# Seeding one head's mask in PSUM with a ScalarE copy instead of a TensorE product, in graph attention on eight cores

## The chip, the cores and the metric

The kernel runs on one Trainium2 chip, on all 8 NeuronCores, with the same program on each. Each core takes two of the 16 batch elements, and nothing passes between the cores. The metric is the device time of the slowest core in microseconds (us), lower is better.

## The reference, cut to what matters

```python
h = maximum(layernorm(x, axis=-1), 0.0)              # x (16, 512, 512)
q, k, v = heads(h @ Wq + bq), heads(h @ Wk + bk), heads(h @ Wv + bv)   # 16 heads of 32
scores = einsum('bhqd,bhkd->bhqk', q, k) / sqrt(32)
scores = where(adj[:, None] == 0, -inf, scores)      # adj (16, 512, 512), one mask for all heads
attn = softmax(scores, axis=-1)
out = merge_heads(einsum('bhqk,bhkd->bhqd', attn, v))
return x + (out @ Wo + bo)
```

Everything is float32. The mask is the same for all 16 heads of a batch element, and 0/1 numbers `adj` decide it.

## The kernel before

**Tiling.** A batch element has 512 rows, in T = 4 tiles of P = 128, and 16 heads in G = 4 groups of HG = 4. A core so has 2 x 4 = 8 groups, numbered u = 0 to 7 here. In a group the keys go tile by tile, s = 0 to 3, and I call group u with key tile s the slot (u,s). There are 32 slots. In a slot each of the four heads j = 0 to 3 has one score tile, 128 keys by 512 queries, in one of two PSUM banks: heads 0 and 2 in `score_bank[0]`, heads 1 and 3 in `score_bank[1]`.

**A score (`score`, lines 1014 and 1015).** The tile is made by two TensorE products that add up in the bank. The first (L1014) multiplies the identity with the mask tile `mask_k`, both bf16, 128x512; it opens the accumulation (`start=True`). The second (L1015) multiplies the stacked keys with the stacked queries, 98 rows deep, in float32 bits. Before a score, TensorE waits for `exp_done`, until ScalarE has read the same bank two scores earlier. Then ScalarE takes the exponential of the bank into `probs` (`exponential`, L651) and raises `exp_done`.

**What else runs.** In the order that `steps_of` gives, and which all engines follow, TensorE has between the scores: the products for the maxima of the next group's scores (L991, called x below, which VectorE reduces with the mask at L775; there are three banks for them, so TensorE waits for `max_done`), the projections of later groups and of the output (L937, 12 products for each item q, k, v, w or o), transposes (h, b, and m, the maxima's; L962, L967, L970), the product of the probabilities with v of the slot before (`values`, L1039, after the fourth score, in the last group after the second), and once in a group the sums (L1048). GpSimd adds up `probs` into `prob_sum` (`add_tiles`, L517 and L524) and takes part in a Newton step for the reciprocal of the sums with VectorE (`correct`, L808). SyncE's queue moves the split keys and queries to the stacks (`stack`, L390: 12 DMAs after each k item, and two more for the maxima's rows, L399, after each m item).

**The order around the fourth score.** A long slot has an item between its scores 1 and 2; its steps are for instance `S0 x S1 x | k0 x k1 x k2 hi S2 x lo S3 x x`. A short slot has none: `S0 x S1 x | S2 x S3 x`, or with the maxima `S0 m hi lo S1 | S2 S3`. Short in this sense are (0,2), (0,3), (2,2), (2,3), (5,2), (6,0) and all four of group 7; (1,2) and (1,3) have only transposes (h) there. In ScalarE's order the exponential of head 1 is followed, by the slot, by the item's evacuation, by `sums_log` (slot 1 of a group), or at once by the exponential of head 2.

Of the kernel before, what the change touches and what calls it, by code (L numbers as in the profile page):

```python
# [33 lines left out]
DH = 32  # L34
HG = P // DH
# [36 lines left out]
MAX_SHARE = [5, 7, 4, 0]  # L72
MAX_FIRST = [0, 5, 12, 16]
MAX_BANKS = 3
PARTS = 3


# [4 lines left out]
MASKED_LATER = [[()] * 4] * 8  # L82
# [44 lines left out]
def steps_of(items, s, later):  # L127
# [6 lines left out]
    def product():  # L134
        return [("max", products.pop(0))] if products else []

    def whole(it):
        return [("part", (it, part)) for part in range(PARTS)] + [("hi", it), ("lo", it)]

    parts = range(PARTS)  # L140
    steps = []
    if s == 0 and rest:

        steps = [("part", (rest[0], 0))] + product()
        parts = range(1, PARTS)
    steps += [("score", 0)] + [step for it in light for step in whole(it)] + product()
# [5 lines left out]
    if rest:  # L152
        it = rest.pop(0)
        for part in parts:
            steps += [("part", (it, part))] + (product() if part < PARTS - 1 else [])
        steps += [("hi", it)]
# [11 lines left out]
def build_kernel(nc, x, adj, Wq, bq, Wk, bk, Wv, bv, Wo, bo, out):  # L168
    B, S, D = x.shape
    T = S // P  # L170
# [5 lines left out]
    SCORES = HG * T  # L176
# [30 lines left out]
    with ExitStack() as ctx:  # L207
        def sb(name, shape, dt):
            return ctx.enter_context(nc.sbuf_tensor(name, shape, dt))

        def bank(name):
            return ctx.enter_context(nc.psum_tensor(name, [P, 512], F32))

        def sem(name):
            return ctx.enter_context(nc.semaphore(name))
# [6 lines left out]
        k_stack, q_stack = stacks[:, :, 0, :, :], stacks[:, :, 1, :, :]  # L222
# [10 lines left out]
        mask_k = sb("mask_k", [P, T, S], BF16)  # L233
# [30 lines left out]
        work = [bank("work0"), bank("work1")]  # L264
        max_bank = [bank(f"max{n}") for n in range(MAX_BANKS)]
        score_bank = [bank("score0"), bank("score1")]
# [16 lines left out]
        work_full, hi_ready, split_ready = map(sem, ["work_full", "hi_ready", "split_ready"])  # L283
        v_ready, mask_k_ready, out_ready = map(sem, ["v_ready", "mask_k_ready", "out_ready"])
        passed = sem("passed")
        max_full, max_done = map(sem, ["max_full", "max_done"])
        score_full, exp_done, value_done = map(sem, ["score_full", "exp_done", "value_done"])
        add_done, vector_add_done, later_masked = map(sem, ["add_done", "vector_add_done", "later_masked"])
# [5 lines left out]
        def wait(eng, s, value):  # L294

            if value > 0:
                eng.wait_ge(s, value)
# [19 lines left out]
        def max_bank_of(phase, g, n):  # L317

            return max_bank[(phase + g + n) % MAX_BANKS]

        def tile_and_head(u, n):

            return (n % T, n // T) if u == 0 else (n // HG, n % HG)
# [9 lines left out]
        def prologue_bank(n):  # L333
            return prologue_banks[n % len(prologue_banks)]

        def prologue_emptied(n):

            kind = PROLOGUE[n]
            for kinds, signal in (("vw", v_ready), ("b", mask_k_ready), ("hqkm", split_ready)):
                if kind in kinds:  # L340
                    return signal, sum(k in kinds for k in PROLOGUE[:n + 1])
# [230 lines left out]
        def _(act):  # L572
# [67 lines left out]
            def exponential(b, g, s, j):  # L640
                u = b * G + g
                if j == 0:

                    wait(act, value_done, u * T + (s - 1))

                if s == 1 and j in VECTOR_ADDS:
                    wait(act, vector_add_done, (u - 1) * len(VECTOR_ADDS) + VECTOR_ADDS.index(j) + 1)
                elif u < B * G - 1 or s < 2:
                    wait(act, add_done, u * ADDS + {0: 5 + j - ADDS, 1: 9 + j - ADDS, 2: j + 1, 3: j + 1}[s])
                act.wait_ge(score_full, u * SCORES + (s * HG + j + 1))  # L650
                act.activation(probs[:, s % 2, j, :], score_bank[j % 2][:, :], ACT.Exp,  # L651
                               scale=SCALE).then_inc(exp_done, 1)

            def copy_values(u, g):

                act.wait_ge(value_done, u * T + T)
                wait(act, attn_ready, u - 1)
                act.activation(attn[:, g % 2, :], value_bank[:, :], ACT.Copy, scale=-1.0).then_inc(value_copied, 1)
# [31 lines left out]
            for b, _ in batches():  # L690
                first = b == 0
                for g in range(4):
                    for s in range(4):
                        u = b * G + g
# [23 lines left out]
            u = B * G - 1  # L718
# [211 lines left out]
        def _(pe):  # L930
            def project(to, pairs, part):

                parts_ = range(PARTS) if part is None else (part,)
                size = len(pairs) // PARTS
                for n, (lhs, rhs) in enumerate(pairs):
# [46 lines left out]
            def maximum(u, phase, g, n):  # L982
# [4 lines left out]
                if u > 0 and n == 0:  # L987
                    pe.wait_ge(stack_in, u * (STACK_DMAS * DMA))
                wait(pe, max_done, u * MAXIMA + (n + 1 - MAX_BANKS))
                t, j = tile_and_head(u, n)  # L990
# [3 lines left out]
            def score(b, g, s, j, slot):  # L994

                u = b * G + g
                if (u, s, j) == (1, 0, 0):

                    pe.wait_ge(stack_ones, STACK_SLOTS - 1)
                if j == 0 and s == 0:  # L1000

                    pe.wait_ge(rows_in, (u + 1) * (2 * DMA))
                if j == 0 and g == 0:

                    pe.wait_ge(mask_k_ready, b * T + (s + 1))
                if u == 0 and s == 0 and j < 2:

                    used = [n for n in range(len(PROLOGUE)) if prologue_bank(n) is score_bank[j]]
                    pe.wait_ge(*prologue_emptied(used[-1]))

                wait(pe, exp_done, u * SCORES + (s * HG + j - 1))
                to = score_bank[j % 2]
                if j not in MASKED_LATER[u][s]:
                    pe.matmul(to[:, :], identb[:, :], mask_k[:, s, :], start=True, stop=False)  # L1014
                pe.matmul(to[:, :], k_stack[0:3 * DH + 2, slot, j, s * P:(s + 1) * P],  # L1015
                          q_stack[0:3 * DH + 2, slot, j, :], start=(j in MASKED_LATER[u][s]), stop=True).then_inc(score_full, 1)

            def values(b, g, s):

# [35 lines left out]
            def wait_bank(b, k):  # L1055

                items = items_of(b)
                if k < 2 and b == 0:
                    used = [n for n in range(len(PROLOGUE)) if prologue_bank(n) is bank_number(0, k)]
                    pe.wait_ge(*prologue_emptied(used[-1]))  # L1060
                    return
                if k < 2:

                    pe.wait_ge(mask_k_ready, b * T + (T - 1 + k))
                    return
                _, _, kind, nth = items[k - 2]
                if kind == "d":
                    pe.wait_ge(sum_copied, b * G + items[k - 2][0])
                    return
                if kind in emptied:  # L1070
                    before = {"v": b * T + 2, "w": b * T + T, "b": b * T + T, "o": b * T - T}[kind]
                    pe.wait_ge(emptied[kind], before + (nth + 1))
                else:
                    done = sum(it[2] in "hqkm" for it in items[:k - 2]) + 1
                    pe.wait_ge(split_ready, splits_before(b) + done)
# [64 lines left out]
            for b, phase in batches():  # L1140
                first = b == 0
                last = b == B - 1
                for g in range(4):
                    u = b * G + g
# [73 lines left out]
```

## Time and profile before

| | |
|---|---|
| time, median of 3 runs | 274.76 us (273.55 to 275.31) |
| profiled execution, slowest core (6) | span 272.7 us |
| spans of the 8 cores in it | 267.8 to 272.7 us |
| busy on core 6 | TensorE 249.3, VectorE 171.0, GpSimd 152.0, ScalarE 130.8 us |
| slots | first score product 52.4 us, last 257.3 us |

The span is of one execution, from its first to its last instruction on core 6, and times in the rows count from its start. The runs' median is 2.1 us above it. The slots take 205 of the 272.7 us; before them are loads, layer norm and the first projections, after them the last output.

### The profile page before, as it was taken

What the parts mean: (1) busy time and instruction counts of PE and PEld (TensorE: products, weight loads), DVE (VectorE), ACT (ScalarE), POOL (GpSimd) and SP (SyncE); (2) the same over time, 40 slices, a digit from 0 to 9 for tenths busy, and PEclk for the clock granted to TensorE, in tenths of its full rate; (3) what the DMA queues carried; (4) which work ended last, traced back from release to release, by engine and by line L of the source; (5) the groups of instructions that cost most, each with busy time, mean ns of one, the idle gap of its engine ahead of it and who ended that gap; (6) DMA issues with size and microseconds to landing.
All of it is one profiled execution on the core that took longest, in us unless ns stands there. A gap on an engine that the chain in (4) does not pass through costs nothing.

```text
span 272.7 us, 3872 instructions; the slowest of 8 cores (267.8 to 272.7 us)
## 1 busy us (share of the span) xinstructions
PE 249.3 (91%) x1250; PEld 148.3 (54%) x1268; DVE 171.0 (63%) x359; ACT 130.8 (48%) x228; POOL 152.0 (56%) x118
## 2 busy tenths in 40 slices
PE   7499599999899999984899999999999799998995
PEld 7488487664356565532466555565545266522563
DVE  3672959367697877679647145734697977353144
ACT  1444250345446655562364648444853434387630
POOL 5446651036825980897059834885399539875200
PEclk9659989999999999999599999999999999999999
DMA  6859997003700671180005400378117201110004
GB/s 152 269 140 324 260 214 222 5 0 70 164 2 0 157 185 51 30 201 4 0 0 134 104 0 0 71 163 266 43 45 165 65 1 38 44 38 0 2 0 154
DMA packets 16676, 25.82 MB, mean 95 GB/s; under 512 B 3984, under 2 KB 4240, under 8 KB 16656
## 3 DMA queue, kind: packets, MB, share of 16 engines
q1 hardware_dynamic: 16592, 25.56, 35.4%
q8 instruction: 10, 0.16, 0.3%
q14 instruction: 10, 0.08, 0.1%
q10 hardware_dynamic: 64, 0.02, 0.0%
HBM read 10.75 MB, written 2.10 MB: 47 GB/s over the span
## 4 chain that ended last, share of the span: by engine, by line
PE 58%; DVE 13%; SPq 12%; issue 6%; DMA 5%; ACT 3%; POOL 1%; DVEq 0%; ACTq 0%
PE work L937 19%; PE score L1015 9%; PE max L991 8%; PE value L1039 7%; PE score L1014 6%; SPq L390 6%; DVE max L775 5%; DMA res<-in_adj_dram 3%; DVE mask_q L765 3%; SPq L408 3%; DVE newton L808 2%; PE work L1048 2%; SPq L372 2%; DVE top L775 1%; ACT probs L651 1%
## 5 line engine op out<-in xcount | busy, mean ns | idle before, releaser
L775 DVE CUSTOM_DVE_ANT_0 max<-max,mask_q 128x512 f32<-128x512 f32 x128 | 87.1, 709 | 49.7 <-PE max L991 35.3
L651 ACT ACTIVATE probs<-score 128x512 f32<-128x512 f32 x128 | 74.7, 598 | 56.7 <-PE score L1015 51.8
L1015 PE MATMUL score<-stacks 98*128 98x512 f32 x128 | 73.8, 591 | 0.3 <-DMA stacks<-top_lo 0.3
L524 POOL TENSOR_TENSOR prob_sum<-prob_sum,probs 128x512 f32<-128x512 f32 x49 | 63.1, 1318 | 5.5 <-ACT probs L651 5.4
L517 POOL TENSOR_TENSOR prob_sum<-probs 128x512 f32<-128x512 f32 x28 | 36.3, 1318 | 48.9 <-ACT probs L651 24.8
L991 PE MATMUL max<-stacks 96*128 96x512 f32 x128 | 50.9, 414 | 4.1 <-DVE top L775 3.9
L1014 PE MATMUL score<-mask_k,identb 128*128 128x512 bf16 x110 | 43.4, 394 | 3.1 <-ACT probs L651 1.7
L1014 PEld LDWEIGHTS score<-mask_k,identb 128*128 128x128 bf16 x128 | 12.5, 98 | 45.0 <-issue 32.2
L991 PEld LDWEIGHTS max<-stacks 96*128 96x128 f32 x128 | 24.3, 193 | 19.1 <-DVE top L775 14.0
L1039 PE MATMUL value<-probs,v_sb 128*32 128x512 f32 x256 | 34.3, 608 | 0.0
L1015 PEld LDWEIGHTS score<-stacks 98*128 98x128 f32 x128 | 26.0, 203 | 0.1
L808 DVE SCALAR_TENSOR_TENSOR newton<-newton,attn 128x512 f32<-128x512 f32 x8 | 17.2, 2151 | 7.1 <-POOL newton L489 7.0
L775 DVE DVE_READ_ACCUMULATOR2_ANT top<- 128x1 f32 x128 | 18.0, 141 | 0.0
L500 POOL TENSOR_TENSOR attn_lo<-attn,attn_hi 128x512 fp32r<-128x512 f32 x4 | 5.2, 1295 | 22.2 <-ACT attn_hi L675 22.2
L594 ACT ACTIVATE parts<-work,bias_q 128x512 fp32r<-128x512 f32 x7 | 4.8, 687 | 19.4 <-PE work L937 19.4
L937 PE MATMUL work<-h_hi,wq_hi 128*128 128x512 f32 x28 | 12.4, 442 | 0.5 <-ACT mask_k L614 0.5
L605 ACT COPY v_sb<-work 128x512 f32<-128x512 f32 x7 | 4.1, 587 | 17.9 <-PE work L937 17.9
L1039 PEld LDWEIGHTS value<-probs,v_sb 128*32 128x32 f32 x256 | 5.5, 109 | 12.5 <-issue 11.2
L937 PE MATMUL work<-h_hi,wq_lo 128*128 128x512 f32 x28 | 11.7, 418 | 0.0
L937 PE MATMUL work<-wv_hi,h_hi 128*128 128x512 f32 x28 | 11.7, 418 | 0.0
L494 POOL TENSOR_TENSOR attn<-newton,recip 128x512 f32<-128x512 f32 x7 | 10.4, 1479 | 2.1 <-DVE newton L808 2.1
L937 PE MATMUL work<-h_lo,wq_hi 128*128 128x512 f32 x28 | 11.5, 411 | 0.0
(142 smaller groups left out, 393.9 us busy)
## 6 DMA issues: line engine op xcount, KB each, us to landing
stacks<-parts SPq DMA_DIRECT2D x84, 128.0 KB, 2.3
x_sb<-in_x_dram SPq DMA_DIRECT2D x12, 256.0 KB, 4.2
stacks<-attn_hi SPq DMA_DIRECT2D x12, 128.0 KB, 2.3
probs<-in_L_gnn_Wq_dram SPq DMA_DIRECT2D x2, 512.0 KB, 8.1
probs<-in_L_gnn_Wk_dram SPq DMA_DIRECT2D x1, 1024.0 KB, 11.9
prob_sum<-in_L_gnn_Wv_dram SPq DMA_DIRECT2D x1, 1024.0 KB, 11.0
res<-in_adj_dram SPq DMA_DIRECT2D x4, 256.0 KB, 7.9
probs<-in_L_gnn_Wo_dram SPq DMA_DIRECT2D x1, 1024.0 KB, 11.6
```

What stands on the lines that cost most here:

```text
L390: sp.dma_start(stacks[DH * r:DH * (r + 1), slot, :, j, :].bitcast(F32), source[DH * j:DH * (j + 1), pair, :].bitcast(F32)).then_inc(first_ ...
L494: pool.tensor_tensor(attn[:, g % 2, :], newton[:, :], recip[:, :], ALU.mult).then_inc(attn_scaled, 1)
L517: pool.tensor_tensor(prob_sum[:, j, :], probs[:, 0, j, :], probs[:, 1, j, :], ALU.add).then_inc(add_done, 1)
L524: pool.tensor_tensor(prob_sum[:, j, :], prob_sum[:, j, :], probs[:, s % 2, j, :], ALU.add).then_inc(add_done, 1)
L651: act.activation(probs[:, s % 2, j, :], score_bank[j % 2][:, :], ACT.Exp, scale=SCALE).then_inc(exp_done, 1)
L775: dve.tensor_tensor_reduce(scores[:, :], scores[:, :], mask_q[:, t, :], 1.0, NEG_MAX, ALU.add, ALU.max, top[:, j * T + t:j * T + t + 1]).t ...
L808: dve.scalar_tensor_tensor(newton[:, :], newton[:, :], -2.0, attn[:, g % 2, :], ALU.add, ALU.mult).then_inc(newton_ready, 1)
L937: mm = pe.matmul(to[:, :], lhs, rhs, start=(n == 0), stop=(n == len(pairs) - 1))
L991: pe.matmul(max_bank_of(phase, g, n)[:, :], q_stack[0:3 * DH, slot, j, t * P:(t + 1) * P], k_stack[0:3 * DH, slot, j, :], start=True, stop ...
L1014: pe.matmul(to[:, :], identb[:, :], mask_k[:, s, :], start=True, stop=False)
L1015: pe.matmul(to[:, :], k_stack[0:3 * DH + 2, slot, j, s * P:(s + 1) * P], q_stack[0:3 * DH + 2, slot, j, :], start=(j in MASKED_LATER[u][s] ...
L1039: mm = pe.matmul(value_bank[DH * j:DH * (j + 1), :], v_sb[:, s, h * DH:(h + 1) * DH], probs[:, s % 2, j, :], start=(s == 0), stop=(s == T ...
```

## The change

For head 3 the mask product L1014 is dropped. In its place ScalarE copies the mask tile into the bank, right after its exponential of head 1, which used the same bank, has completed. TensorE waits for this copy (`score_seeded`) ahead of head 3's score product, which now adds to what lies in the bank. Heads 0 to 2 are as before. `SEEDED = (3,)`, so j + 2 in SEEDED holds for j = 1. (`MASKED_LATER` is empty for every slot.)

```diff
+SEEDED = (3,)
+        score_seeded = sem("score_seeded")
...
                 act.activation(probs[:, s % 2, j, :], score_bank[j % 2][:, :], ACT.Exp,
                                scale=SCALE).then_inc(exp_done, 1)
+                if j + 2 in SEEDED:
+                    if g == 0:
+                        act.wait_ge(mask_k_ready, b * T + (s + 1))
+                    act.wait_ge(exp_done, u * SCORES + (s * HG + j + 1))
+                    act.copy(score_bank[j % 2][:, :], mask_k[:, s, :]).then_inc(score_seeded, 1)
...
                 wait(pe, exp_done, u * SCORES + (s * HG + j - 1))
                 to = score_bank[j % 2]
-                if j not in MASKED_LATER[u][s]:
+                if j in SEEDED:
+                    pe.wait_ge(score_seeded, (u * T + s) * len(SEEDED) + SEEDED.index(j) + 1)
+                else:
                     pe.matmul(to[:, :], identb[:, :], mask_k[:, s, :], start=True, stop=False)
                 pe.matmul(to[:, :], k_stack[0:3 * DH + 2, slot, j, s * P:(s + 1) * P],
-                          q_stack[0:3 * DH + 2, slot, j, :], start=(j in MASKED_LATER[u][s]), stop=True).then_inc(score_full, 1)
+                          q_stack[0:3 * DH + 2, slot, j, :], start=False, stop=True,
+                          skip_group_check=(j in SEEDED)).then_inc(score_full, 1)
```

## Rows read from the trace of the kernel before

**Rows 1.** Of the page: busy time of the engines, and the chain by engine.

```profile
PE 249.3 (91%) x1250; PEld 148.3 (54%) x1268; DVE 171.0 (63%) x359; ACT 130.8 (48%) x228; POOL 152.0 (56%) x118
...
PE 58%; DVE 13%; SPq 12%; issue 6%; DMA 5%; ACT 3%; POOL 1%; DVEq 0%; ACTq 0%
```

**Rows 2.** Of the page: groups of instructions; busy us, mean ns | idle us before, releaser.

```profile
L651 ACT ACTIVATE probs<-score 128x512 f32<-128x512 f32 x128 | 74.7, 598 | 56.7 <-PE score L1015 51.8
...
L1014 PE MATMUL score<-mask_k,identb 128*128 128x512 bf16 x110 | 43.4, 394 | 3.1 <-ACT probs L651 1.7
...
L605 ACT COPY v_sb<-work 128x512 f32<-128x512 f32 x7 | 4.1, 587 | 17.9 <-PE work L937 17.9
```

**Rows 3.** The chain in order of time: start us, us, what.

```profile
74.53 0.50 PE max L991
...
99.79 0.24 PE max L991
...
134.07 0.45 PE score L1014
...
191.39 0.23 PE score L1014
...
249.12 0.39 PE score L1014
```

**Rows 4.** Timeline of slot (0,2): start us, us, engine, line, operation.

```profile
65.76 2.68 ACT L651 ACTIVATE probs<-score 128x512 f32<-128x512 f32 x4 [1.61 <-PE score L1015]
...
67.17 0.58 PE L1015 MATMUL score<-stacks 98*128 98x512 f32 x1
...
67.67 1.06 PE L1039 MATMUL value<-probs,v_sb 128*32 128x512 f32 x8
```

**Rows 5.** Timeline, a product and the weight load of the next.

```profile
138.47 0.40 PE L937 MATMUL work<-h_hi,wk_hi 128*128 128x512 f32 x1
138.47 0.19 PEld L937 LDWEIGHTS work<-h_lo,wk_hi 128*128 128x128 f32 x1
```

**Rows 6.** Timeline: two dependent ScalarE operations; slot (7,3).

```profile
239.21 0.72 ACT L672 ACTIVATE attn<-attn,bias_v 128x512 f32<-128x512 f32 x1
...
239.96 0.62 ACT L675 CAST wv_hi<-attn 128x512 fp32r<-128x512 f32 x1
...
254.59 1.08 ACT L651 ACTIVATE probs<-score 128x512 f32<-128x512 f32 x2 [1.32 <-PE score L1015]
...
257.25 0.59 PE L1015 MATMUL score<-stacks 98*128 98x512 f32 x1
```

**Rows 7.** Timeline of slot (1,3).

```profile
96.39 0.60 ACT L651 ACTIVATE probs<-score 128x512 f32<-128x512 f32 x1 [0.24 <-POOL prob_sum L524]
...
97.60 1.06 PE L1039 MATMUL value<-probs,v_sb 128*32 128x512 f32 x8
```

**Rows 8.** Timeline of GpSimd, VectorE and TensorE around group 3.

```profile
116.31 8.71 POOL L524 TENSOR_TENSOR prob_sum<-prob_sum,probs 128x512 f32<-128x512 f32 x7
...
120.03 6.79 DVE L808 SCALAR_TENSOR_TENSOR newton<-newton,attn 128x512 f32<-128x512 f32 x1
...
130.26 0.79 PE L991 MATMUL max<-stacks 96*128 96x512 f32 x1 [3.90 <-DVE top L775]
```

**Rows 9.** One stretch of time: us, busy of PE, PEld, DVE, ACT, POOL, PEclk, DMA.

```profile
130.20:134.00 3.80, 3.74 (x10) 2.32 (x10) 2.52 (x8) 0.95 (x2) 0.00 (x0) 0.50 0.00 0
```

**Rows 10.** The chain from group 0 to group 1.

```profile
63.99 0.62 DVE parts L785
...
71.69 2.80 DMA stacks<-parts
```

**Rows 11.** Timeline of VectorE before slot (6,0).

```profile
212.12 3.44 DVE L875 TENSOR_TENSOR res<-res,bo_all 128x512 f32<-128x512 f32 x2
```

**Rows 12.** The chain in slot (7,1) on ScalarE.

```profile
246.56 0.50 ACT probs L651
...
248.58 0.50 ACT probs L651
```

## The prediction

> **What bounds the kernel now.** I read the page first, then the chain in order of time, then for each of the 32 slots the starts of its four scores and exponentials. The page says that TensorE is busy 91% of the span, ScalarE 48%, and that 58% of the chain is TensorE work [rows 1]. The question is, for each slot's fourth score, whether the chain runs through it. In the chain in order of time one looks for an L1014 piece at that place. A mask product costs 0.23 us there at the full clock and 0.45 us just after 130 us, where the granted clock is 0.50, that is 1.2 of 2.4 GHz [rows 3, 9]. Its own row says 394 ns [rows 2], but products overlap, and the next one ends 0.23 us later; the step in the chain is the price.
>
> **What goes: 32 mask products.** 17 of them lie on stretches where TensorE works back to back and the chain follows it: (0,0), (1,0), (1,1), (2,0), (3,0) to (3,3), (4,0) to (4,3), (5,0), (6,1), (6,2), (7,2), (7,3). That is 16 x 0.23 + 0.45 (slot (3,0), at half clock) = 4.1 us. In all of them the copy is done in time: the tightest of the 17 is (7,3), where the exponentials of heads 0 and 1 end at 255.67 and the fourth score starts at 257.25, 1.58 us later [rows 6]. A copy ends some 0.63 us after the exponential (next part).
>
> The other 15 products are worth nothing, or their slots lose. They stand in four stretches:
> - (0,1) to (0,3) lie beside SyncE's queue: VectorE's low part of k at 63.99 is followed by 12 DMAs that land at 74.49, and TensorE's next maxima product waits for them until 74.53 [rows 3, 10].
> - (1,2) and (1,3): VectorE's maxima hold TensorE up in (1,2).
> - (2,1) to (2,3) lie beside GpSimd's run of seven additions, 116.31 to 125.02. VectorE's Newton step stands from 120.03 to 126.82 and ends only after that run; TensorE then waits 3.90 us, until 130.26 [rows 8]. What is earlier or later on TensorE by one us here is not seen.
> - (5,1) to (6,0), beside SyncE's queue and the same pattern of VectorE and GpSimd [rows 11], then (6,3), (7,0) and (7,1), where the chain is on ScalarE and GpSimd.
>
> **What comes: 32 ScalarE copies.** No row shows ScalarE writing PSUM. The nearest row is the copy of the same shape out of PSUM, 587 ns [rows 2]. I take 0.60, with bounds of 0.45 and 1.2 (twice the row). The Trainium skill (ScalarE: Activation LUTs, Step-by-step) says that PSUM is ScalarE's lower-latency port as a destination. By it the copy would be under the 587 ns and the losses below a little smaller; no row here shows it, and nothing below uses it.
>
> The copy waits for the completion of the exponential before it. Two dependent operations show the cost: 0.72 long, the next starts 0.75 later [rows 6], so 0.03 us of gap. Exponentials without such a wait follow each other by 0.50 [rows 12]. So ScalarE has 0.03 + 0.60 more in each slot (the exponential itself is 0.60 but the next may start after 0.50, and the copy gives that 0.10 back at its own end). 32 x 0.63 = 20 us, and its 48% become about 55%. What is queued behind the copy on ScalarE: the h or k evacuations, `sums_log`, the exponential of head 2. In long slots TensorE is then inside an item for 2 us or more, so nobody waits. The wait for `mask_k_ready` is long met.
>
> In **short slots** the fourth score follows head 1's exponential at once, and here the copy takes the place of the old wait. In (0,2) the four exponentials run 65.76 to 68.44, the second about 66.44 to 67.04; the fourth score started at 67.17 and the next product at 67.67 [rows 4]. Now: 67.04 + 0.03 + 0.60 = 67.67, then about 0.04 for the signal, then a product after a wait, which takes 0.50 in place of 0.24, since its weights are loaded only then [rows 3]. That ends at 68.21, +0.54 us in spite of the dropped product. In (1,3) the same: 96.39 + 0.60 + 0.03 + 0.60 + 0.04 + 0.50 = 98.16 against 97.60, +0.56 [rows 7].
>
> Which of these losses reach the end:
> - (0,2), (0,3): +0.54 + 0.57, less 0.23 from (0,1). TensorE had arrived at the maxima product of 74.53 just as its DMAs landed, so there is no cover: +0.9.
> - (1,3): +0.56, in front of TensorE's work of (2,0). In (1,2) the copy also holds back an evacuation of h, by less than 0.1.
> - (2,2), (2,3): +1.1, covered by the 3.9 us wait at 130.26; without that cover it would cost its 1.1.
> - (5,2): +0.55, less 0.23 from (5,1). SyncE's DMAs to 213.8 cover it on TensorE. But (5,3)'s exponentials come later, so does GpSimd's last addition, and VectorE's residual additions from 212.12 on, slowed beside GpSimd [rows 11], run into (6,0). Between 0 and 0.3; I take 0.2.
> - (6,0): covered by VectorE's maxima. (7,0): by ScalarE's later wait for GpSimd.
> - (7,1): here the chain is ScalarE itself, exponential after exponential with the sums' copy, logarithm and reciprocal between them, up to 249.08, then TensorE after a wait [rows 3, 12]. A copy more is +0.62.
>
> Losses: 0.9 + 0.56 + 0.05 + 0.2 + 0.62 = 2.3 us. **Sum: -4.1 + 2.3 = -1.8 us.** The profiled span of 272.7 becomes 270.9, and the median, which lies 2.1 us above it, 274.76 becomes **272.9**. By the copy's bounds: at 0.45 five on-path losses of 0.15 less give 272.2, at 1.2 five of 0.6 more give 275.9.
>
> **The weight load** is where the long slots can go wrong. In the rows the weights of a product are loaded during the one before: the load starts with it at 138.47 [rows 5]. Head 3's load has always stood behind a bf16 mask product; now it stands behind a float32 product, with a new wait ahead of it. If it were no longer loaded ahead, the product would cost 0.43 to 0.50 instead of 0.24, and the 0.23 saved would be spent. I take it as hidden, since maxima products, which also have a semaphore wait, step by 0.24 behind projections [rows 3]. The Trainium skill (TensorE: Matmul & The Clock Gate, Part 3, The mechanism) says that a weight load overlaps with running matmuls only when the row groups differ. Both products here use all rows, as the two at 138.47 do, and the trace shows those overlapped; by the rule, case C below would hold.
>
> **The rivals.**
> - A, the losses of the short slots stay hidden. For it: the trace has a wait near every one. Against: at 74.53 the wait is 0.04 us, and (7,1) has no cover at all. Without the losses: 274.76 - 4.1 = 270.7.
> - B, the clock stays up. TensorE stands idle 3.90 us before 130.26, and after it the clock is at half for at least 3.8 us [rows 8, 9]. The losses of (2,2) and (2,3) fill 1.1 us of the idle time. If the clock then does not fall, those 3.8 us take half, 1.9 us less: 271.0. Against: a wait of nearly 3 us stays, and the slowest core must be spared.
> - C, slower: the weight load of head 3's product isn't hidden, on the long slots' fourth score. Price 0.20 x 17 = 3.4 us and so 272.9 + 3.4 = 276.3. It decides from 0.11 us a slot, where 17 slots eat the 1.8 us. Exposed on all of it (0.26 each) it gives 277.3.
> - D, the copy is twice as dear: 275.9, as above.
> - That the product overwrites the seed instead of adding to it: then the mask would be lost for head 3, and the time is the same.
>
> **How the numbers follow.** The forecast has a chance of 0.48, with a range of its own of 271.6 to 274.4; A 0.15, B 0.12, C 0.14, D 0.11. The range 270.6 to 276.4 takes in all but the outer halves of A, B and C, about 0.18. Faster by over 1%, below 272.0, about what a measurement can tell from no change: A, B and the forecast's lower end, 0.30. Slower by over 1%, above 277.5: C's end and D with more losses, 0.07. Within 1%: 0.63.
>
> **What would show it.** Right: 32 ScalarE copies of 0.5 to 0.65 us; 96 mask products; the step from a long slot to the next is 0.23 shorter, in groups 4 and 6 above all; in (0,2) the time from the fourth score's start of old to the v products grows by 0.5; the wait near 130 us is shorter by about 1 us; ScalarE's exponential of head 3 in (7,1) is 0.6 later relative to that of head 0. Wrong: the step in long slots doesn't shrink (C), the copies are long (D), the first maxima product of (1,0) isn't later (A), or no half clock after 130 us (B). The prediction falls as a whole if a stretch I call covered isn't: each of SyncE's and GpSimd's runs hides about 1 us.

## The result, and the profile after

The changed kernel takes **273.01 us** (median of 20 runs) against 275.80 (20 runs of the kernel before): ratio 0.989, 95% interval 0.9864 to 0.9915, so 2.3 to 3.8 us less. In some executions of every kernel the cores of a whole die run at a lower clock and take some per cent longer; these, and any others more than 1.5% above the fastest of their kernel, are left out of all ratios, intervals and means over the cores. The forecast was 1.8 us less, 0.993 as a ratio: the direction was right, the size lies just outside the measured interval. The forecast had put most of its chance on a change within 1%; the measured 1.1% lies just beyond that, and its interval takes 1% in.

The page after. It answers to [rows 1, 2]; L654, L1024, L1025 are L651, L1014, L1015 of before, and L660 is the new copy:

```profile
span 270.4 us, 3898 instructions; the slowest of 8 cores (266.2 to 270.4 us)
...
PE 243.2 (90%) x1236; PEld 146.3 (54%) x1236; DVE 169.5 (63%) x359; ACT 148.9 (55%) x260; POOL 151.8 (56%) x118
...
PE 61%; DVE 12%; SPq 10%; ACT 6%; issue 5%; DMA 4%; POOL 1%; ACTq 0%; DVEq 0%
...
L654 ACT ACTIVATE probs<-score 128x512 f32<-128x512 f32 x128 | 74.0, 597 | 49.3 <-PE score L1025 48.0
...
L1025 PE MATMUL score<-stacks 98*128 98x512 f32 x128 | 67.5, 544 | 5.3 <-ACT score L660 5.3
...
L1024 PE MATMUL score<-mask_k,identb 128*128 128x512 bf16 x96 | 37.4, 389 | 3.0 <-DMA stacks<-top_lo 1.5
...
L660 ACT CAST score<-mask_k 128x512 f32<-128x512 bf16 x32 | 18.9, 590 | 1.5
```

The 32 copies take 590 ns each, ScalarE rises from 48% to 55%, and TensorE now waits 5.3 us in all for the copies.

**A short slot.** The timeline of (0,2) after, core 5, answering to [rows 4]:

```profile
66.29 1.28 ACT L654 ACTIVATE probs<-score 128x512 f32<-128x512 f32 x2 [1.50 <-PE score L1025]
...
67.66 0.59 ACT L660 CAST score<-mask_k 128x512 f32<-128x512 bf16 x1
...
68.36 0.19 PEld L1025 LDWEIGHTS score<-stacks 98*128 98x128 f32 x1 [0.99 <-ACT probs L654]
68.39 0.47 PE L1025 MATMUL score<-stacks 98*128 98x512 f32 x1 [0.58 <-ACT score L660]
...
68.79 1.06 PE L1050 MATMUL value<-probs,v_sb 128*32 128x512 f32 x8
```

The copy ends at 68.25, the weights begin at 68.36, and the next product comes 0.40 us after the score's start. From the first exponential to the values product it was 67.67 - 65.76 = 1.91 us and is 68.79 - 66.29 = 2.50 us.

**A long slot.** The chain in order of time in (4,0) after, core 5, answering to the step of 191.39 in [rows 3]:

```profile
161.42 0.24 PE score L1025
161.66 0.24 PE max L999
161.90 0.24 PE score L1025
162.13 0.99 PE value L1050 x8
```

The seeded score product at 161.90 costs 0.24 us, as head 2's at 161.42 does behind its bf16 product. Its weights are loaded during the maxima product ahead of it, as the timeline of the same place shows:

```profile
161.50 0.40 PE L999 MATMUL max<-stacks 96*128 96x512 f32 x1
161.50 0.19 PEld L1025 LDWEIGHTS score<-stacks 98*128 98x128 f32 x1
...
161.73 0.40 PE L1025 MATMUL score<-stacks 98*128 98x512 f32 x1
```

**Slot by slot.** The table is made from the starts of the 128 score products: a slot is as long as from its first score to the next slot's, taken as the median of the 8 cores, in one profiled execution of each kernel. The fourth column is the prediction's term.

| slots | before | after | predicted | measured |
|---|---|---|---|---|
| (0,0) to (0,3) | 22.46 | 23.14 | +0.65 | +0.68 |
| (1,0), (1,1) | 14.55 | 14.07 | -0.46 | -0.48 |
| (1,2) | 4.87 | 4.63 | +0.05 | -0.24 |
| (1,3) | 5.54 | 6.17 | +0.56 | +0.63 |
| (2,0) | 6.61 | 6.38 | -0.23 | -0.23 |
| (2,1) to (3,0) | 30.47 | 27.88 | -0.45 | **-2.59** |
| (3,1) to (5,0) | 57.28 | 55.45 | -1.84 | -1.83 |
| (5,1) to (6,0) | 25.23 | 24.95 | +0.20 | -0.28 |
| (6,1) to (6,3) | 20.00 | 19.46 | -0.46 | -0.54 |
| (7,0), (7,1) | 8.58 | 9.24 | +0.62 | +0.66 |
| (7,2) | 5.74 | 7.12 | -0.23 | **+1.38** |
| (7,3) and the end | 18.84 | 18.61 | -0.23 | -0.23 |
| sum | | | -1.8 | -3.1 |

Most rows meet their term within 0.1 us. Two miss by more than a microsecond, with opposite signs, and in both the granted clock changed. Windows of 117 to 138 and of 238 to 254 us of the kernel after, core 0; the columns are those of [rows 9]:

```profile
117.00:138.00 21.00, 16.04 (x77) 8.92 (x79) 17.19 (x28) 12.30 (x22) 13.07 (x11) 1.00 0.20 46
238.00:254.00 16.00, 14.55 (x76) 5.71 (x77) 2.97 (x3) 11.63 (x22) 5.21 (x4) 0.89 0.00 1
```

The same two windows before, core 0:

```profile
117.00:138.00 21.00, 16.58 (x70) 9.00 (x71) 16.26 (x24) 9.82 (x17) 10.58 (x10) 0.84 0.12 29
238.00:254.00 16.00, 15.19 (x94) 5.24 (x88) 5.08 (x5) 11.53 (x22) 7.47 (x5) 1.00 0.00 1
```

In the first window the granted clock was 0.84 in six cores and 0.92 in two before (level 0.50 for 6.8 and for 3.4 us); it is 1.00 in one core, 0.92 in six and 0.84 in one after. From one TensorE product to the next the gap before the maxima product of (3,0) was 4.2 to 4.5 us in all cores. After, it is 3.7 to 3.8 us in four cores. In the other four the clock has fallen already in (2,3), and the gap is 2.2 us. TensorE in one of these, core 5 after:

```profile
122.74 0.46 PE L1025 MATMUL score<-stacks 98*128 98x512 f32 x1 [0.99 <-ACT score L660]
123.13 1.89 PE L1050 MATMUL value<-probs,v_sb 128*32 128x512 f32 x8
...
131.27 0.50 PE L999 MATMUL max<-stacks 96*128 96x512 f32 x1 [1.78 <-DVE top L783]
```

The wait of 3.90 us of [rows 8] is 1.78 here; the values products ahead, 1.89 us instead of 1.06, were at half clock.

Core by core the stretch (2,1) to (3,0) takes only a few lengths after. It is 27.9 us in the core whose clock doesn't fall, and 27.9 us too in the four where it falls ahead of the wait, at 118.8 to 123.2 us. It is 29.5 us in the two with 3.4 us of half clock behind the wait, and 30.7 in the one with 6.8. Before, it was 29.6 and 29.7 us in the two cores with 3.4 us behind the wait and 30.4 to 31.1 in the six with 6.8. So with the same half clock behind the wait the stretch is about as long as it was. Its median fell because five cores have none there any more, and a half clock ahead of the wait is covered by the wait.

In the second window the clock was 1.00 in all eight cores and is 0.89 in five. Where it is 0.89 the level is 0.50 (1.2 GHz) for 3.4 us, from 241.7 to 246.1 us on by the core. The chain there, core 5 after, answering to [rows 12] and what follows 249.12 in [rows 3]:

```profile
241.40 0.59 ACT probs L654
241.99 0.47 ACT newton L612
242.46 0.51 ACT probs L654
242.97 0.02 issue
243.00 0.28 ACT score L660
...
245.15 0.49 ACT probs L654
245.64 0.05 issue
245.69 0.39 PE score L1024
246.08 0.27 PE score L1025
246.35 1.86 PE max L1044 x8
248.21 1.58 PE value L1050 x8
```

The copy stands in the chain at 243.00. The eight products of L1044 and of L1050 take 1.86 and 1.58 us; in core 3, whose clock stays up, they take 1.00 and 0.86. What TensorE did before the fall, core 5 after:

```profile
243.73 0.47 PE L1025 MATMUL score<-stacks 98*128 98x512 f32 x1 [0.50 <-ACT score L660]
244.68 0.39 PE L1024 MATMUL score<-mask_k,identb 128*128 128x512 bf16 x1 [0.48 <-ACT probs L654]
...
245.69 0.39 PE L1024 MATMUL score<-mask_k,identb 128*128 128x512 bf16 x1 [0.39 <-ACT probs L654]
...
246.28 1.93 PE L1044 MATMUL max<-probs,ones 128*32 128x512 f32 x8
```

Before, core 6 had two such waits there, 0.39 and 0.38 us; the copy adds a third. Core 3 after has all three as well (0.57, 0.49 and 0.39) and keeps its clock.

### The profile page after: what moved, and what is told of

Same layout as the page of the kernel before. It is cut to its first block, busy times and chain, and to the rows that moved or that the text cites. A ratio compares the mean times of both kernels' runs of the same rounds, so it can differ in the third digit from the quotient of the medians.

```text
span 270.4 us, 3898 instructions; the slowest of 8 cores (266.2 to 270.4 us)
## 1 busy us (share of the span) xinstructions
PE 243.2 (90%) x1236; PEld 146.3 (54%) x1236; DVE 169.5 (63%) x359; ACT 148.9 (55%) x260; POOL 151.8 (56%) x118
## 4 chain that ended last, share of the span: by engine, by line
PE 61%; DVE 12%; SPq 10%; ACT 6%; issue 5%; DMA 4%; POOL 1%; ACTq 0%; DVEq 0%
PE work L945 20%; PE value L1050 9%; PE max L999 9%; PE score L1025 8%; PE score L1024 6%; DVE max L783 4%; SPq L393 3%; DVE mask_q L773 3%; DMA res<-in_adj_dram 3%; ACT probs L654 2%; SPq L375 2%; DVE newton L816 2%; SPq L411 2%; PE work L1059 2%; PE max L1044 1%
## 5 line engine op out<-in xcount | busy, mean ns | idle before, releaser
L654 ACT ACTIVATE probs<-score 128x512 f32<-128x512 f32 x128 | 74.0, 597 | 49.3 <-PE score L1025 48.0
L1025 PE MATMUL score<-stacks 98*128 98x512 f32 x128 | 67.5, 544 | 5.3 <-ACT score L660 5.3
L1024 PE MATMUL score<-mask_k,identb 128*128 128x512 bf16 x96 | 37.4, 389 | 3.0 <-DMA stacks<-top_lo 1.5
L1050 PE MATMUL value<-probs,v_sb 128*32 128x512 f32 x256 | 35.6, 629 | 0.0
L1025 PEld LDWEIGHTS score<-stacks 98*128 98x128 f32 x128 | 25.2, 197 | 9.9 <-ACT probs L654 8.5
L1024 PEld LDWEIGHTS score<-mask_k,identb 128*128 128x128 bf16 x96 | 9.3, 97 | 35.6 <-issue 23.8
L660 ACT CAST score<-mask_k 128x512 f32<-128x512 bf16 x32 | 18.9, 590 | 1.5
L1050 PEld LDWEIGHTS value<-probs,v_sb 128*32 128x32 f32 x256 | 5.6, 110 | 12.6 <-issue 11.2
L945 PE MATMUL work<-h_hi,wk_hi 128*128 128x512 f32 x28 | 11.1, 398 | 0.5 <-POOL wk_lo L534 0.5
L945 PE MATMUL work<-wv_lo,h_hi 128*128 128x512 f32 x28 | 11.4, 408 | 0.0
```

The lines of the kernel that those rows point to most:

```text
L660: act.copy(score_bank[j % 2][:, :], mask_k[:, s, :]).then_inc(score_seeded, 1)
L945: mm = pe.matmul(to[:, :], lhs, rhs, start=(n == 0), stop=(n == len(pairs) - 1))
L1050: mm = pe.matmul(value_bank[DH * j:DH * (j + 1), :], v_sb[:, s, h * DH:(h + 1) * DH], probs[:, s % 2, j, :], start=(s == 0), stop=(s == T ...
```

## The experiments

For each run every core's span and mean clock are known too. The mean span over all cores and all executions of a kernel ("core mean" below) is steadier than the slowest core's time, and is compared within one group of runs, since it differs between groups: the kernel before has 271.1, 269.9 and 269.7 us in the three.

**1. Where the gain is.** Theory Q: the slot terms hold, and the rest is the clock around (3,0). The copy is made by a table of slots:

```diff
-SEEDED = (3,)
+SHORT = {(0,2), (0,3), (1,3), (2,2), (2,3), (5,2), (6,0), (7,0), (7,1)}
+SEEDED = [[(3,) if (u, s) not in SHORT else () for s in range(4)] for u in range(8)]
...
-                if j + 2 in SEEDED:
+                if j + 2 in SEEDED[u][s]:
```

`e1_long`, the copy outside the short slots only:

> The copy replaces head 3's mask product only in the 23 slots outside (0,2), (0,3), (1,3), (2,2), (2,3), (5,2), (6,0), (7,0), (7,1). Theory P (the slots' terms add up as predicted: 0.23 us off the path for each fourth score whose copy is done in time, 0.54 us lost in each short slot): every long slot keeps its shorter step, every short slot is back at its old one (4.0 us for (0,2)), the losses of 2.3 us are gone, and the time is some 4.3 us below before, ratio 0.984. Theory Q (a good part of the whole change's 2.8 us came from TensorE's clock around group 3, because the short slots' later products shorten the idle time there): then slots (2,3) and (3,0) together are back at 18.5 us or more, from 16.1 in the whole change and 19.0 before, and the long version gains on the whole change only what the other short slots give, about 1.5 to 2 us less the 2.4 us of the clock: the same time as the whole change.

Measured: 272.62 against 276.56 us, ratio 0.9884 (0.9824 to 0.9945); core mean 267.8 against 271.1, -3.3 us, at an unchanged mean clock (0.976 in both). The short slots are back at or near their old length, (0,2) 4.00, (1,3) 5.61 for 5.54, (7,1) 4.77 for 4.54, and (7,2) is 5.49 in all cores. But (3,0) is 13.20 again: with the short slots' losses their effect on the clock is gone too. The time is that of the whole change, as theory Q has it, and not theory P's ratio of 0.984.

`e2_short`, the copy in these nine slots only (`not in` becomes `in`):

> The copy only in the nine slots that e1_long leaves out. Theory P without a clock: 2.3 us slower than before, or a little less, since no long slot gains: ratio 1.008. Theory Q: slots (2,3) and (3,0) together fall from 19.0 to about 16.5 us, so that the sum comes out near before, within 1 us. In group 7 a half clock shows around 242 to 249 us in some cores, with (7,2) at 7.1 instead of 5.7 us, as in the whole change, if the idle time in (7,1) makes it; if that was the long slots' doing, (7,2) stays at 5.7.

Measured: 278.62, ratio 1.0081 (1.0048 to 1.0114), core mean +3.0. (0,2), (2,2), (5,2) are +0.5 to +0.6 us each, (1,3) +0.56, (7,1) +0.49. (3,0) falls to 11.54, and (7,2) is 7.4 in three cores. So the nine short slots lose by themselves; the other 23 carry the gain. The ratio is theory P's to the digit, and theory Q's time, within 1 us of before, missed, although the effect on (3,0) is there: (2,3) and (3,0) together are 17.7 us where 16.5 was expected. The sum of both parts, -3.3 + 3.0, isn't the whole's -1.6 to -3.1 (by the group of the kernel before), and that stays open. In the profiled execution only 1.5 of the 3 us lie behind the first score; the rest lies ahead of it (51.7 against 50.2 us), where no score has run and the copy can't be the cause.

`e3_not_in_7`, the whole change without (7,0) and (7,1):

> The whole change without (7,0) and (7,1). If the copy in (7,1) opens the pauses after which TensorE's clock fell in five of eight cores: (7,1) is back at 4.5 from 5.0 us, (7,2) is at 5.5 in all cores from 7.1, and the kernel is 1.5 to 2 us faster than the whole change. If the clock falls there by its own rhythm, only the 0.5 us of (7,1) come back.

Measured: 272.54, ratio 0.9882 (0.9807 to 0.9956), core mean 267.9. (7,1) is 4.64, (7,2) 5.49, and no core has a half clock there. Over all profiles, (7,2) is over 7 us in 11 of 32 cores with the copy in (7,0) and (7,1) (5 of 8 in the whole change, 3 in `e2_short`, 2 in `e11_yield_all`, 1 in `e8_twice`), and in none of 64 cores of the eight kernels with the mask product there. So the copy there brings it about, though only in some cores, and the 7.12 us of the table, a median with five of eight, is high for this program. The time is the whole change's all the same, within an interval of 2 us each way, so what these two copies cost in the timed median isn't settled.

`e4_gap`, the copy in (2,2) and (2,3) only:

> The copy only in (2,2) and (2,3). Theory P without a clock: no difference, since the 1.1 us lie beside GpSimd's additions. Theory Q: (2,3) and (3,0) together are 1.5 to 2.5 us shorter than before's 19.0, and the kernel is faster by that, ratio 0.992, though it only adds ScalarE copies in front of waiting products.

Measured: 275.07, ratio 0.9965 (0.9926 to 1.0004), core mean -0.4. (2,2) and (2,3) are 0.53 and 0.29 longer, (3,0) is 13.17 -> 11.51: the three together -0.84 us, with the gap at 3.5 us in seven cores, from between 4.2 and 4.5, and the clock at 0.92 in seven and 1.00 in one in the window of 117 to 138. Two copies that delay TensorE here make the stretch shorter, by less than theory Q's 1.5 to 2.5 us. In the timed median the sign isn't certain.

**2. Is it the clock?** `e5_fill` is the kernel before, with one maxima product made 11 times ahead of head 2's score in (3,0), so that TensorE works where it stood idle:

```diff
+FILL = {(4, 2): 11}
...
-                pe.matmul(max_bank_of(phase, g, n)[:, :], ...).then_inc(max_full, 1)
+                for _ in range(FILL.get((u, n), 1)):
+                    mm = pe.matmul(max_bank_of(phase, g, n)[:, :], ...)
+                mm.then_inc(max_full, 1)
```

> The kernel before, with no copy at all; only the maxima product in front of head 2's score in slot (3,0) is run 11 times into its own bank instead of once, before it is signalled. That is 10 x 0.24 = 2.4 us of TensorE work put in the wait of 3.9 us near 128 us, where VectorE stands. If TensorE's clock falls because of that wait, the half clock after it goes in most cores, slot (3,0) shrinks from 13.2 to about 11 us, and the kernel is 2 us faster, ratio 0.993, though it does more work. If the half clock comes from something else, (3,0) stays at 13 us and the ratio is 1.00.

Measured: 273.28 and 274.25 us against 275.72, too few for a ratio. The filled stretch and its window, core 2 of this run:

```profile
126.23 2.73 PE L1006 MATMUL max<-stacks 96*128 96x512 f32 x11
...
131.46 0.50 PE L1006 MATMUL max<-stacks 96*128 96x512 f32 x1 [1.58 <-DVE top L789]
...
117.00:138.00 21.00, 18.29 (x91) 9.42 (x90) 17.41 (x29) 10.74 (x20) 13.13 (x11) 1.00 0.29 67
```

Ten products of no use, 2.4 us of work, make (3,0) 2.4 us shorter, 13.17 -> 10.79. The window of 117 to 138 has a clock of 1.00 in seven cores and 0.92 in one. Two of the seven, cores 1 and 6, say nothing of the filling: there the Newton step took 0.67 us and no such wait came. Of the other six five keep their clock, where before all eight lost it. So the half clock of [rows 9] comes from that one wait.

**3. Is it the wait's cause?** In [rows 8] VectorE's Newton step stands behind GpSimd's additions. `e10_yield` is the kernel before, with GpSimd waiting for it:

```diff
+YIELD = {(2, 2, 3), (5, 2, 3)}
...
                     pool.wait_ge(exp_done, u * SCORES + (s * HG + j + 1))
+                    if (u, s, j) in YIELD:
+                        pool.wait_ge(newton_ready, u)
```

> The kernel before with GpSimd's two waits for the Newton step alone, no copy. Slot (3,0) took 13.2 us before and 6.6 in the long version with the waits, (6,0) 6.0 and 5.3. If the waits did that: 6.6 + 0.7 us less, about 268.5 us, ratio 0.974, and the copies in the long slots account for the other 4 us of that version's 12. If the copies were needed for it, (3,0) stays over 8 us.

Measured: 268.11 against 276.24 us, ratio 0.971 (0.9635 to 0.9785); core mean 263.7 against 269.7, -5.9. The timeline of GpSimd and VectorE, core 4:

```profile
116.38 3.74 POOL L535 TENSOR_TENSOR prob_sum<-prob_sum,probs 128x512 f32<-128x512 f32 x3
120.90 6.54 POOL L535 TENSOR_TENSOR prob_sum<-prob_sum,probs 128x512 f32<-128x512 f32 x4 [0.78 <-ACT probs L662]
...
120.10 0.67 DVE L824 SCALAR_TENSOR_TENSOR newton<-newton,attn 128x512 f32<-128x512 f32 x1
```

GpSimd pauses for 0.78 us and the Newton step takes 0.67 instead of 6.79 us. (3,0) is 6.61 long instead of 13.17, with a full clock in all eight cores, and (6,0) 5.32 instead of 6.04.

`e11_yield_all` is the whole change with these two waits:

> The whole change with GpSimd's two waits. The long wait of TensorE near 128 us is gone, so nothing covers (2,2) and (2,3), and no half clock there can be saved. By my terms against the kernel before with the waits (e10): 17 products of 0.23 = 3.9 us gained, losses of 0.9 + 0.56 + 0.05 + 0.6 as before and 1.1 of (2,2) and (2,3), uncovered now, so 0.7 us net, ratio of the two 0.997, with (7,2) at 7.1 us in some cores. Against the long version with the waits (263.6): 3 to 4 us slower. If the short slots' losses don't reach the end, it is as fast as that one.

Measured: 269.13, ratio 0.977 (0.9669 to 0.9871); core mean 263.4 against 263.7 without the change. Once TensorE no longer waits before (3,0), the whole change gives nothing that these runs can tell. Here nothing covers a half clock in (2,3) either: the stretch (2,1) to (3,0) is 25.8 us in the three cores that have one and 24.3 in the other five.

`e7_long_yield` has the two waits and the copy outside the short slots:

> The version with the copy in the long slots only; besides, GpSimd waits ahead of its addition of head 3 in (2,2) and in (5,2) until VectorE's Newton step is done. In one core of that version's profile the Newton step came through in 0.79 us instead of 7.01, and the core was 5 us shorter. If GpSimd's run of additions is what VectorE's step stands behind: the step takes 0.7 to 0.8 us in all cores, the wait near 128 us is 1.5 to 2.5 us, no half clock follows, (3,0) is near 8 us from 13, and the kernel is 4 to 5 us faster than the long version, ratio to before 0.972. If the one core was chance of another kind: only GpSimd's 0.6 us are lost.

Measured: 263.60 against 275.72, ratio 0.9547 (0.9493 to 0.96). (3,0) is 6.64, under the 8 expected, (6,0) 5.30.

`e12_yield_two` seeds heads 2 and 3 in the long slots, with the two waits, in (1,2), (7,2) and (7,3) only head 3:

> The long version with the waits, and in 20 of its 23 slots head 2's mask too is copied by ScalarE, after the exponential of head 0. Each long slot then steps 0.23 us faster once more, (4,0) from 6.40 to 6.17: 16 or so such slots on the path, 3.5 us, ratio to before 0.942. Against it: ScalarE's second copy pushes head 1's exponential and the copies of the values and sums back by 0.1 to 0.6 us, and its busy time rises by 12 us; if that reaches TensorE, slots (x,1) grow instead.

Measured: **259.22** against 276.24, ratio 0.9395 (0.9321 to 0.9469), the best of all. Its page:

```profile
PE 233.9 (91%) x1209; PEld 142.6 (56%) x1225; DVE 168.1 (66%) x359; ACT 155.1 (60%) x271; POOL 151.9 (59%) x118
...
L1035 PE MATMUL score<-stacks 98*128 98x512 f32 x128 | 64.3, 521 | 0.0
...
L1034 PE MATMUL score<-mask_k,identb 128*128 128x512 bf16 x69 | 26.8, 389 | 3.8 <-ACT probs L664 2.0
...
L670 ACT CAST score<-mask_k 128x512 f32<-128x512 bf16 x43 | 25.4, 591 | 2.0
```

43 copies, and TensorE waits for none of them (0.0 idle ahead of L1035). A long slot gains 0.23 us a second time: (4,0) 6.61, 6.40, 6.14 with none, one and two heads seeded.

**4. The copy's price.** `e8_twice` makes the copy twice:

```diff
+                    act.copy(score_bank[j % 2][:, :], mask_k[:, s, :]).then_inc(first_seeded, 1)
+                    act.wait_ge(first_seeded, seeded_before(u, s) + SEEDED[u][s].index(j + 2) + 1)
                     act.copy(score_bank[j % 2][:, :], mask_k[:, s, :]).then_inc(score_seeded, 1)
```

> The whole change, with the copy made twice, one after the other. By the terms: each short slot 0.6 us longer again, (0,2) at 5.2 and (1,3) at 6.8 us, (7,1) 0.6 longer; in the long slots two copies take 1.25 us of the 1.5 to 3.1 us of distance, so (4,0) stays at 6.40 and (4,1) at 7.24. If the long slots grow as well, ScalarE was nearer to the bound than I thought.

Measured: 277.88 in one execution. The short slots grow by another 0.6 to 0.8, (0,2) 4.58 -> 5.21, (1,3) 6.17 -> 6.89, (7,0) 4.22 -> 5.05, and (1,2) by 0.53; (7,1) grows by 0.31, where 0.6 was expected. The long slots keep their gain: (4,0) 6.40, (4,1) 7.24 as with one copy. A half clock also appears in seven cores at 72 to 78 us, behind the longer waits of (0,2) and (0,3).

`e9_nomask` has neither the copy nor the product for head 3, which so gets no mask; its score product opens the bank itself. Against the kernel before:

```diff
-                if j not in MASKED_LATER[u][s]:
+                if j not in SEEDED:
                     pe.matmul(to[:, :], identb[:, :], mask_k[:, s, :], start=True, stop=False)
                 pe.matmul(to[:, :], k_stack[0:3 * DH + 2, slot, j, s * P:(s + 1) * P],
-                          q_stack[0:3 * DH + 2, slot, j, :], start=(j in MASKED_LATER[u][s]), stop=True).then_inc(score_full, 1)
+                          q_stack[0:3 * DH + 2, slot, j, :], start=(j in SEEDED), stop=True,
+                          skip_group_check=(j in SEEDED)).then_inc(score_full, 1)
```

> Head 3's mask is left out altogether: no mask product and no copy, its score product opens the bank itself. By the terms: the long slots have the same steps as in the whole change (6.40, 7.24, 6.44), which says that the copy is free there; the short slots fall under before, (0,2) to 3.8 us instead of 4.6, so that 0.8 us of each is the copy and its wait, (7,1) is back at 4.5 us, and the half clock in (7,2) is gone. If the long slots are shorter still, the copy or its wait costs there too.

Measured: 272.75 in one execution. (4,0) is 6.40 and (4,1) 7.24, as with the copy: in long slots the copy costs nothing. In short slots it is the whole loss, (0,2) 3.85 against 4.58. The ScalarE chain of (7,1), from the first exponential's start to the last one's end, is 3.58 us here as before and 4.24 after: the copy's 0.66. The slot (7,1) by its score starts is 5.01 all the same, and not the 4.5 expected; its first score now starts 2.35 us ahead of the chain, not 1.88, so the slot by its score starts hides that the chain is as before. And (7,2) is 7.1 in two cores, so a half clock can come there without a copy too, once the mask product is gone.

## Why the prediction was right, and where it was wrong

**The price of a mask product** held: the long slots whose length shows it gained 0.18 to 0.27 each, and (4,0) twice that with two heads seeded. (0,0), one of the 17, gained nothing: 5.15 in all kernels. Of the other 15, "worth nothing", the sum itself credits (0,1) and (5,1) with 0.23 each, and they are 0.23 and 0.25 shorter. **The weight load** stayed hidden, so case C is out: 0.24 us at 161.90. The rule of the Trainium skill (TensorE: Matmul & The Clock Gate, Part 3, The mechanism) that a load overlaps with running products only when the row groups differ would have given C; the trace doesn't agree with it, since at 161.50 a 98-row load lies under a 96-row product (neither uses all rows, as the prediction has it). The same section also lets a load run ahead into a background weight buffer; no run here shows whether that is what happens.

**The copy** was taken as 0.60 and is 0.59, so case D is out; `e8_twice` shows that a copy of twice the length costs in the short slots and not in the long ones. The page ScalarE: Activation LUTs, Step-by-step, of the Trainium skill, calls PSUM the lower-latency destination; no gain is seen, 590 ns into PSUM beside 587 out of it [rows 2]. The signal took 0.11 us and not 0.04, the product after a wait 0.40 and not 0.50; these cancel, with 0.03 us from the load's start to the product's. (0,2) lost 2.50 - 1.91 = 0.59 us where 0.54 was forecast, since 0.09 us and not 0.03 lie between the exponential and the copy. So it is in all eight slots of groups 0 and 4, whose copy also waits for `mask_k_ready`; in the other 24 it is 0.03.

**The overwritten seed** is out too: the product adds, and head 3's scores carry the mask.

**Rival A** is out: (1,3) lost 0.63 us for 0.56, the chain of (7,1) 0.66 for 0.62. (0,1) to (0,3) lost 0.68 for 0.9, which with (0,0)'s missing 0.23 makes the first row of the table agree.

**What failed** is the step "What is earlier or later on TensorE by one us here is not seen", with its (2,2), (2,3) "covered by the 3.9 us wait". They were covered, but the cover has a price that depends on its length. The delay made the wait shorter, and a half clock behind it is left in three cores instead of eight, in one of them for 6.8 us instead of in six: -2.59 us for the stretch where -0.45 was forecast. That is rival B in part, to which 0.12 was given because "a wait of nearly 3 us stays"; 3.3 us stay in four cores and 1.8 in the other four, and the half clock goes in some cores and stays in others. `e4_gap`, which only delays TensorE there, gains 0.84 in the stretch, and `e5_fill` 2.4 by filling it. The size varies from one execution to the next, and much of the -2.59 is luck: `e3_not_in_7`, the same program up to there, has 6.11 + 11.55 in (2,3) and (3,0), the whole change 6.87 + 9.24, and only two of its cores have no half clock behind the wait.

**What no case foresaw** is the same effect the other way round. (7,1) got a third short wait, and in five cores (7,2) ran at half clock: +1.38 instead of -0.23. `e3_not_in_7` removes it; that it came in as many as five cores is luck as well. The two misses are -2.14 and +1.61, so 0.53 us of gain stays in the slots' sum. In the timed runs nothing of it shows: over 14 executions after and 31 before the mean clock is 0.977 and 0.978, and the core mean 268.1 against 270.6, -2.5 us. Against the three groups of the kernel before it is -3.1, -1.9 and -1.6, so it is known to about a microsecond only. In the profiled executions, then, the sum came out near the forecast partly because two clock effects cancelled.

**Two smaller terms:** (1,2) was held to be VectorE's and gained 0.24 (0.29 off), so its chain did run through the fourth score. (5,1) to (6,0), forecast +0.2, gave -0.28; the median there mixes cores from 5.8 to 7.1 us for (6,0), and no experiment took it apart further. These 0.77 us and the 0.53 of the clocks are the whole distance from -1.8 to -3.1. [Rows 8] were read short by one operation: behind its seven additions GpSimd goes on without a pause, core 6 before,

```profile
124.95 1.33 POOL L500 TENSOR_TENSOR attn_lo<-attn,attn_hi 128x512 fp32r<-128x512 f32 x1
```

and VectorE's Newton step ends at 126.82, 0.54 us after this one.

**Open:** why one core's clock falls and another's doesn't, with the same waits ahead; why (0,0) gained nothing; why the two parts of the change don't add up to the whole; and how the gain of each timed run divides into clock and slots, since the slots are known from one profiled execution of each kernel.

## What to carry to other kernels

Moving a TensorE operation to an engine with spare time pays where TensorE's queue is already behind other work by more than the moved operation takes, and costs its full length where the moved operation lands on the old wait: choose by place, not for all (-3.3 and +3.0 us here). A long wait on TensorE is not just its own length: look at the granted clock behind it, and cost each change of a wait's length with that. And ask first what the wait is for: one pause of 0.78 us of GpSimd made (3,0) 6.6 us shorter, and with its twin it was worth more (8.1 us in the slowest core, 5.9 in the core mean) than all of this change.

## What the runs showed of the hardware

A float32 `scalar_tensor_tensor` of VectorE, 128x512, all in SBUF, took 6.8 to 7.0 us while GpSimd worked tile to tile without a pause, and ended 0.54 us after GpSimd's last operation of that run (core 6 before); with a pause it took 0.67 us. In core 1 of `e1_long` it came through in the middle of GpSimd's additions, and the next VectorE work took 5.80 us instead of 2.49. VectorE, core 1 of that run:

```profile
117.39 0.79 DVE L822 SCALAR_TENSOR_TENSOR newton<-newton,attn 128x512 f32<-128x512 f32 x1
118.10 5.80 DVE L779 TENSOR_SCALAR mask_q<-x_sb 128x512 bf16<-128x512 int32 x4
```

and core 2:

```profile
118.58 7.01 DVE L822 SCALAR_TENSOR_TENSOR newton<-newton,attn 128x512 f32<-128x512 f32 x1
...
125.52 2.49 DVE L779 TENSOR_SCALAR mask_q<-x_sb 128x512 bf16<-128x512 int32 x4
```

Core 1 was 261.9 us long, the others 266.0 to 270.7; its (3,0) took 7.8 us. The step came through in this way in 5 of the 72 cores profiled without GpSimd's waits (two in `e5_fill`, two in `e9_nomask`). In core 1 as in core 2 it started 0.2 us ahead of GpSimd's next addition, so why it came through isn't shown.

In the kernel before, the granted clock fell to half in all eight cores, during or just behind the one wait of 3.9 to 4.1 us [rows 8, 9]. It also fell where TensorE had three waits of 0.4 to 0.5 us with work between them, but not in every core; and core 0 after had a wait of 3.3 us before (3,0) and kept its clock. And a ScalarE copy can seed a PSUM bank to which a float32 product with `start=False` then adds, at 590 ns of ScalarE for 0.23 us of TensorE.
